# A graph-network and LSTM kernel on one core: the first chunk of the second block's graph layers in halves, with plain float32 aggregation

## What was changed

Both groups of the first chunk run in halves (before: only the first). Their normalised rows go as one plain float32 array `s_t` to TensorE and are multiplied once with a float32 copy of the adjacency, `adj_f`, in place of three products of heads and tails; VectorE's tails of these rows are gone. ScalarE makes the upper rows with the rectifier included. The transposes back to rows of groups 2 to 5 are placed anew among the steps of the first chunk, the transposes of the last LSTM weights go to other banks (`LSTM_BANK`), and the copy of the last group's `z2` on ScalarE comes after the first batchnorms. `whole(g)` translates a group's number into the counts of the semaphores. Cut to its core:

```diff
+        adj_f = at("adj_f", [P, TT, N], F32, AT_S + 12 * KIB)
+        def whole(g):
+            return 2 * g + 2 if g < 2 else g + 3
+        LSTM_BANK = {4: 3, 5: 0, 6: 1}
 # GpSimd
-            for h in range(2):
+            for g, h in ((g, h) for g in range(2) for h in range(2)):
...
 # TensorE
-            for h in range(2):
-                pe.wait_ge(y_ready, h + 1)
+            for k, h in ((k, h) for k in range(2) for h in range(2)):
+                pe.wait_ge(y_ready, 2 * k + h + 1)
+                if (k, h) == (1, 1):
+                    pe.wait_ge(wl_done, 5)
...
-            pe.wait_ge(y_ready, 3)
-            pe.wait_ge(z2_sb, 2 + NG)
-            rows_again(1, 6)
-            pe.wait_ge(y_ready, 4)
-            pe.wait_ge(x1_ready, 2)
-            rows_again(0, 4)
-            pe.wait_ge(wl_done, NMAT)
-            pe.wait_ge(n_tail, FIRST_TAILS + 1)
-            aggregate(0, adj_hi, adj_lo, agg2_ps, range(0, HB))
-            pe.wait_ge(y_ready, 5)
-            pe.wait_ge(x1_ready, 3)
-            rows_again(1, 6)
-            pe.wait_ge(n_tail, FIRST_TAILS + 2)
-            aggregate(0, adj_hi, adj_lo, agg2_ps, range(HB, GB))
+            def first_aggregate(k, h):
+                pe.wait_ge(n_act, FIRST_TILES + 2 * k + h + 1)
+                pe.wait_ge(n_head, FIRST_TILES + 2 * k + h + 1)
+                for b in range(h * HB, (h + 1) * HB):
+                    for m in range(TT):
+                        rows = slice((m * GB + b) * D, (m * GB + b + 1) * D)
+                        last = pe.matmul(ps[:, 2 * k + h, (b % 2) * N:(b % 2 + 1) * N], s_t[:, k, rows], adj_f[:, m, :],
+                                         start=m == 0 and b % 2 == 0, stop=m == TT - 1, skip_group_check=True)
+                last.then_inc(agg2_ps, 1)
+            def rows_first(g, bank):
+                pe.wait_ge(y_ready, whole(g))
+                rows_again(g % 2, bank)
...
             def write_whole(k):
-                pe.wait_ge(x1_ready, 4 + k)
...
+            pe.wait_ge(z2_sb, 2 + NG)
+            rows_first(2, 6)
+            pe.wait_ge(x1_ready, 2)
             write_whole(0)
+            pe.wait_ge(wl_done, 6)
+            first_aggregate(0, 0)
+            pe.wait_ge(wl_done, NMAT)
+            first_aggregate(0, 1)
+            first_aggregate(1, 0)
             first_weights(0, 0)
-            rows_ahead(0, 0)
-            aggregate_rows(0, 1)
+            pe.wait_ge(agg2_tail, 2)
+            rows_first(3, 0)
+            first_aggregate(1, 1)
+            pe.wait_ge(x1_ready, whole(2))
             write_whole(1)
-            second_weights(0, 0, True)
+            second_weights(0, 0, 3)
             first_weights(0, 1)
-            rows_ahead(0, 1)
+            pe.wait_ge(agg2_tail, 4)
+            rows_first(4, 2)
             second_aggregate(0, 0)
-            second_weights(0, 1, True)
+            pe.wait_ge(u_tail, 2)
+            rows_first(5, 0)
+            second_weights(0, 1, 4)
+            pe.wait_ge(x1_ready, whole(5))
             aggregate_rows(1, 0)
             second_aggregate(0, 1)
 # ScalarE
-            lstm_head(4, ps[:, 0, :])
-            act.wait_ge(last_stats, 2)
-            act.activation(z2[:, NG - 1, :], both(6), ACT.Copy).then_inc(z2_sb, 1)
+            for n in range(CHUNKS, NMAT):
+                lstm_head(n, ps[:, LSTM_BANK[n], :])
...
+            def first_rows(k, h):
+                n = 2 * k + h
+                tiles = s_t[:, k, :].rearrange("p (t b d) -> p t b d", t=TT, b=GB)
+                act.wait_ge(stat_ready, FIRST_STATS + n + 1)
                 for b in range(h * HB, (h + 1) * HB):
                     m = GB + b
-                    last = act.activation(normed2[:, 0, 1, b, :], x_row[:, b, 1, :], ACT.Identity,
-                                          bias=shift[:, 0, m:m + 1], scale=rstd[:, 0, m:m + 1])
+                    last = act.activation(tiles[:, 1, b, :], x_row[:, k * GB + b, 1, :], ACT.Relu,
+                                          bias=shift[:, k, m:m + 1], scale=rstd[:, k, m:m + 1])
                 last.then_inc(n_act, 1)
...
+                act.wait_ge(n_ready, FIRST_TILES + n + 1)
+                act.activation(tiles[:, 0, h * HB:(h + 1) * HB, :], normed2[:, k, 0, h * HB:(h + 1) * HB, :],
+                               ACT.Relu).then_inc(n_head, 1)
+            for k in range(2):
+                for h in range(2):
+                    first_batchnormed(k, h)
+            act.wait_ge(last_stats, 2)
+            act.activation(z2[:, NG - 1, :], both(6), ACT.Copy).then_inc(z2_sb, 1)
+            batchnormed(1, 0)
+            first_rows(0, 0)
+            seed_1(0, 0)
+            first_rows(0, 1)
+            batchnormed(1, 1)
+            first_aggregated_head(0, 0)
+            first_rows(1, 0)
+            first_aggregated_head(0, 1)
+            first_rows(1, 1)
+            first_aggregated_head(1, 0)
+            first_weights_out(0, 0)
             batchnormed(2, 0)
...
 # VectorE
+            dve.tensor_copy(adj_f[:, :, :], adj_t[:, :, :])
...
+            lstm_tail(CHUNKS - 1, ps[:, CHUNKS - 1, :])
             second_out(CHUNKS - 1, 0)
-            lstm_tail(CHUNKS - 1, ps[:, CHUNKS - 1, :])
...
-            for h in range(2):
-                first_half_group(h)
-            for n in range(5, NMAT):
-                lstm_tail(n, ps[:, n % 4, :])
-            first_half_tail(0)
-            add_rows(0, 1, 6)
-            dve.wait_ge(x1_ready, 3)
-            row_stats(0, 1)
-            first_half_tail(1)
-            add_rows(1, 0, 4)
-            aggregated_tail(0, 0)
-            add_rows(1, 1, 6)
-            rows_tail(normed2, FIRST_TILES + 2, 1)
-            add_rows(2, 0, 0)
+            first_half_group(0, 0)
+            first_half_group(0, 1)
+            lstm_tail(6, ps[:, LSTM_BANK[6], :])
+            first_half_group(1, 0)
+            first_half_group(1, 1)
+            first_aggregated_tail(0, 0)
+            first_aggregated_tail(0, 1)
+            add_rows(1, 0, 6)
             next_stats(1, 0)
-            aggregated_tail(0, 1)
+            add_rows(1, 1, 0)
+            first_aggregated_tail(1, 0)
+            first_aggregated_tail(1, 1)
             second_weights_tail(0, 0)
-            add_rows(2, 1, 2)
             next_stats(1, 1)
-            rows_tail(normed2, FIRST_TILES + 3, 0)
+            add_rows(2, 0, 2)
+            rows_tail(normed2, FIRST_TILES + whole(2) - 1, 0)
+            add_rows(2, 1, 0)
             layers_tail(0, 0)
...
```

More of the change, by code:

```diff
@@ L455, in _ @@
             root(2, bnt[:, 1, 0:1], bnt[:, 0, 0:1])
-            for h in range(2):
-                v, less_mean = (half_rows(lnt[:, 0, t, :], h) for t in (4, 5))
-                root_, shift_ = half_rows(rstd[:, 0, :], h), half_rows(shift[:, 0, :], h)
-                pool.wait_ge(st_ready, FIRST_STATS + h + 1)
+            for g, h in ((g, h) for g in range(2) for h in range(2)):
+                v, less_mean = (half_rows(lnt[:, g, t, :], h) for t in (4, 5))
+                root_, shift_ = half_rows(rstd[:, g, :], h), half_rows(shift[:, g, :], h)
+                pool.wait_ge(st_ready, FIRST_STATS + 2 * g + h + 1)
                 link(pool.tensor_tensor(root_, v, minus_half, ALU.pow))
                 pool.tensor_tensor(shift_, less_mean, root_, ALU.mult).then_inc(stat_ready, 1)
-                pool.wait_ge(stat_ready, FIRST_STATS + h + 1)
-                pool.wait_ge(y_ready, 2)
+                pool.wait_ge(stat_ready, FIRST_STATS + 2 * g + h + 1)
+                pool.wait_ge(y_ready, whole(g))
                 for b in range(h * HB, (h + 1) * HB):
-                    last = pool.tensor_scalar(normed2[:, 0, 0, b, :], x_row[:, b, 0, :],
-                                              rstd[:, 0, b:b + 1], shift[:, 0, b:b + 1], ALU.mult, ALU.add)
+                    last = pool.tensor_scalar(normed2[:, g, 0, b, :], x_row[:, g * GB + b, 0, :],
+                                              rstd[:, g, b:b + 1], shift[:, g, b:b + 1], ALU.mult, ALU.add)
                 last.then_inc(n_ready, 1)
-            for g in range(1, NG):
+            for g in range(2, NG):
                 k = g % 2
-                layernorm_stats(FIRST_STATS + g + 1, lnst[:, k, :, :], [lnt[:, k, t, :] for t in range(6)], rstd[:, k, :], shift[:, k, :],
-                                FIRST_TILES + g if g > 1 else 0)
-                normalise(normed2, FIRST_TILES + g + 1, g, rstd[:, k, :], shift[:, k, :], FIRST_TAILS + g)
+                layernorm_stats(FIRST_STATS + whole(g) - 1, lnst[:, k, :, :], [lnt[:, k, t, :] for t in range(6)],
+                                rstd[:, k, :], shift[:, k, :], FIRST_TILES + whole(g - 2))
+                normalise(normed2, FIRST_TILES + whole(g - 2) + 1, g, rstd[:, k, :], shift[:, k, :],
+                          FIRST_TAILS + g - 3 if g >= 4 else 0)
         @block.tensor
@@ L597, in transpose_lstm @@
                     for q in range(GATES):
```

(120 more changed lines are left out.)

7 lines of the change are left out of this document (removed).

## What the kernel has to compute

```python
def L0(features, A, W1, b1, g1, be1, W2, b2, g2, be2):        # first block
    A_norm = A + eye(n)
    deg = sum(A_norm, 0) + sum(A_norm, 1) - diagonal(A_norm)
    A_hat = A_norm * rsqrt(deg)[:, None] * rsqrt(deg)[None, :]
    h = relu(batchnorm(einsum('nm,bmd->bnd', A_hat, features) @ W1.T + b1, g1, be1))
    return batchnorm(h @ W2.T + b2, g2, be2)                   # over all graphs and nodes

def L1(x, adj, Wg0, bg0, Wg1, bg1, Wih, Whh, bih, bhh):        # second block
    h = relu(einsum('ts,bsh->bth', adj, x @ Wg0 + bg0))        # graph layer 1
    h = relu(einsum('ts,bsh->bth', adj, h @ Wg1 + bg1))        # graph layer 2
    for p in 1, 2, 3, 4:                                       # an LSTM over windows of p nodes
        last = lstm_last(Wih[p-1], Whh[p-1], bih[p-1], bhh[p-1], windows(h, p))
        h[:, last node of each window] = last
    return h

x = x + L0(relu(layernorm(x)), adj, ...)
x = x + L1(relu(layernorm(x)), adj, ...)
```

## Baseline

| | |
|---|---|
| time, median of 3 runs | 457.42 us (457.41 to 457.55) |
| the profiled execution's own time | 455.98 us |
| its span in the profile | 454.2 us |
| busy: TensorE / VectorE / ScalarE / GpSimd | 426.2 / 348.9 / 316.0 / 91.4 us |
| second batchnorm of the first block known | at 102.1 us |
| both graph layers of the first chunk's second group end on TensorE | at 141 us |
| graph layers of all groups end | at 196.6 us |

### Its profile

One profiled execution on the slowest core, in us unless ns is written; L12 is line 12 of the kernel. 1 busy time (PEld: TensorE's weight loads), 2 busy tenths in 40 slices (PEclk: granted clock), 3 DMA queues, 4 the chain that ended last, 5 costly groups with the idle time before them and its releaser, 6 DMA issues.

```text
span 454.2 us, 6481 instructions
## 1 busy us (share of the span) xinstructions
PE 426.2 (94%) x2273; PEld 360.3 (79%) x2273; DVE 348.9 (77%) x747; ACT 316.0 (70%) x529; POOL 91.4 (20%) x194
## 2 busy tenths in 40 slices
PE   4999987987799999999899999999999999999994
PEld 3767873446698989887688888899999898888783
DVE  6997976788677765459999877777868886867575
ACT  3876848918696888779989776757766656454453
POOL 4999200004579952000000000000000000000000
PEclk9999999996999999999999999999999999999997
DMA  7900000000000000000000000000000010111103
GB/s 251 320 23 1 1 0 1 0 1 0 0 1 2 1 2 1 0 1 0 1 1 2 0 0 1 0 1 1 2 0 25 23 48 0 48 31 41 46 25 92
DMA packets 17301, 11.30 MB, mean 25 GB/s; under 512 B 587, under 2 KB 17142, under 8 KB 17270
## 3 DMA queue, kind: packets, MB, share of 16 engines
q1 hardware_dynamic: 17270, 10.90, 8.2%
HBM read 6.71 MB, written 4.19 MB: 24 GB/s over the span
## 4 chain that ended last, share of the span: by engine, by line
PE 71%; DVE 11%; POOL 7%; ACT 7%; issue 2%; DMA 1%; ACTq 0%; POOLq 0%; DVEq 0%
PE ps L479 20%; PE ps L480 20%; PE ps L481 20%; PE ps L613 5%; POOL normed L419 3%; PE ps L697 2%; PE ps L503 1%; POOL lnt L447 1%; PE ps L815 1%; DVE lnst L1214 1%; DVE h_lo L1566 1%; DVE gate L1659 1%; DVE gate L1546 1%; DVE lnst L1249 1%; DVE st L1305 1%
## 5 line engine op out<-in xcount | busy, mean ns | idle before, releaser
L1043 ACT ACTIVATE gate<-ps,lbias 128x512 f32<-128x512 f32 (+2 forms) x248 | 144.7, 656 | 69.5 <-PE ps L481 66.8
L479 PE MATMUL ps<-h_hi,wl_hi 128*128 128x512 f32 (+3 forms) x256 | 94.5, 369 | 1.3 <-DVE h_lo L1566 1.3
L480 PE MATMUL ps<-h_lo,wl_hi 128*128 128x512 f32 (+3 forms) x256 | 93.9, 367 | 0.0
L481 PE MATMUL ps<-h_hi,wl_lo 128*128 128x512 f32 (+3 forms) x256 | 93.7, 366 | 0.0
L479 PEld LDWEIGHTS ps<-h_hi,wl_hi 128*128 128x128 f32 x256 | 48.4, 189 | 9.7 <-DVE h_lo L1566 2.0
L1661 DVE TENSOR_TENSOR gate<-gate 128x512 f32<-128x512 f32 (+2 forms) x35 | 21.3, 610 | 42.5 <-ACT gate L1043 42.5
L481 PEld LDWEIGHTS ps<-h_hi,wl_lo 128*128 128x128 f32 x256 | 48.4, 189 | 6.9
L480 PEld LDWEIGHTS ps<-h_lo,wl_hi 128*128 128x128 f32 x256 | 48.3, 189 | 6.2
L479 PE MATMUL ps<-mid_hi,wl_hi 128*128 128x512 f32 (+3 forms) x148 | 53.2, 359 | 0.0
L481 PE MATMUL ps<-mid_hi,wl_lo 128*128 128x512 f32 (+3 forms) x148 | 52.2, 353 | 0.0
L480 PE MATMUL ps<-mid_lo,wl_hi 128*128 128x512 f32 (+3 forms) x148 | 52.2, 352 | 0.0
(11 more groups left out here) (192 smaller groups left out, 926.7 us busy)
## 6 DMA issues: line engine op xcount, KB each, us to landing
out_dram<-x_row SPq DMA_DIRECT2D x16, 256.0 KB, 2.3
x_row<-in_x_dram SPq DMA_DIRECT2D x3, 1024.0 KB, 11.2
raw_l<-in_L_gnn_Wih_dram SPq DMA_DIRECT2D x4, 256.0 KB, 6.0
raw_l<-in_L_gnn_Whh_dram SPq DMA_DIRECT2D x3, 256.0 KB, 4.9
x_row<-in_x_dram SPq DMA_DIRECT2D x2, 256.0 KB, 3.5
x_row<-in_x_dram SPq DMA_DIRECT2D x1, 512.0 KB, 5.3
raw_a<-in_adj_dram SPq DMA_DIRECT2D x1, 256.0 KB, 2.6
raw<-in_L_gnn_W_dram SPq DMA_DIRECT2D x2, 128.0 KB, 7.3
```

The source lines that it names most:

```text
L479: pe.matmul(dst, w_hi, m_hi, start=start, stop=False, skip_group_check=True)
L480: pe.matmul(dst, w_hi, m_lo, start=False, stop=False, skip_group_check=True)
L481: return pe.matmul(dst, w_lo, m_hi, start=False, stop=stop, skip_group_check=True)
L1043: act.activation(gate[:, u % SLOTS, f, 0:cols], ps[:, bank_of(u, f), 0:cols], ACT.Tanh if f == 2 else ACT.Sigmoid, bias=lbias[:, col:col + ...
```

## A guess before measuring

A cross-engine chain was taken to bound the first chunk up to its second weights, then TensorE. Second weights near 122 instead of 126.12 us, less 1 us transposes, left 3.2; less 0.2 for clock, 3 us net: 454.4 us, between 452.0 and 457.6.

## On the chip

Faster: a run takes 1.2% less time than it did.

The changed kernel took 451.15 us (median of 4 runs, 450.98 to 453.83) against 457.42 us (a fourth run of the kernel before took 456.72 us): 6.27 us less, a ratio of 0.988 with a 95% interval of 0.9842 to 0.9918. The profiled execution took 451.18 us, its span is 449.3 us. Against the profile of before (455.98 us, span 454.2 us) that is 4.8 us by time and 4.9 us by span; the other 1.4 us are not in this pair of traces.

What follows compares the result with a forecast made beforehand.

Steps and rivals of the forecast that it cites:

- A chain across engines bounds the kernel there, and TensorE afterwards: Second batchnorm to first chunk's second weights: a cross-engine chain binds, TensorE idling 3.9 us; then TensorE until graph layers end.
- Plain products save TensorE 1.2 us a group: Second group's aggregation: three products took 3 us, eight plain ones 1.8 us, saving about 2.4 us for two groups.
- the forecast's ceiling of some 6 us: First chunk: removed TensorE idle time of 3.9 us plus about 2.4 us of saved products, at most some 6 us.
- The second weights start near 122 us: First chunk: VectorE's halves end near 113 us, last half aggregated near 117 to 119, second weights near 122, not 126.12.
- One group's transposes are still owed, 1 us: After the second weights start, TensorE still owes one group's transposes, about 1 us, leaving 3.2 us of gain.
- The stretch at half clock costs 0.2 us more: Around 110 to 115 us: half clock may last longer since TensorE has less early work; 0.2 us taken off.
- The forecast's way to a slower kernel: Serial halves and bank-seed waits idle TensorE, half clock past 120 us, weights cost double: 459 us; chance of slower 0.13.

## Review

### Why the gain was larger than the forecast

The forecast was 3.0 us less, 454.4 us, between 452.0 and 457.6 us; measured were 6.27 us less, 451.15 us, of which 4.9 us show in the traces.

The main cause: the chain from the second batchnorm to the aggregation of the first chunk's second group became shorter by two cuts, and TensorE, which waited for it, came 4.98 us sooner to the second weights, the products with the second graph layer's weights (121.14 instead of 126.12 us). One cut is that the second group runs in halves, the other that the rows go as plain float32, without heads, tails and three products. The cuts are of similar size. With heads, tails and three products put back alone, the graph-layer stretch (from the last products of the first block to the last eviction of the graph layers) was 1.93 us longer than in the changed kernel; with the second group handled whole again alone, 2.59 us longer; the kernel before was 4.88 us longer than the changed one. If the two losses may be added, they make 4.5 us, and some 0.4 us are left for the new order of rows and the earlier batchnorm; these two were not undone alone, and a kernel with only them was not run, so their share is not shown.

Step by step:

- **"A chain across engines bounds the kernel there, and TensorE afterwards": right.** Between the first transposes and the second weights TensorE's idle time fell from 5.19 us (0.39 + 0.90 + 0.81 + 1.63 + 1.46) to 1.65 us (0.93 + 0.72), and the distance won there was nearly all there at the end of the graph layers (196.66 and 191.73 us). The two waits that are left end on ScalarE, not on VectorE.
- **"Plain products save TensorE 1.2 us a group": wrong in sign.** The forecast read 16 records as two groups; each plain float32 product leaves two records, and they are one. At full clock the plain products of a group took 124.23 - 120.89 = 3.34 us (in the kernel with the second group whole), the three products of heads and tails 125.65 - 122.68 = 2.97 us before. In the chain of the changed kernel the four plain products of a half took 1.73 us, 0.43 us each, against 0.12 us for a single-pass product of the same 256 columns. The Trainium skill says in "FP8 and Floating Point Precision", section "TensorE Precision Notes", that true FP32 takes 4 passes through the array. By that rule the ratio would be 4, and the trace comes near it with 0.43 / 0.12 = 3.6. The error raised the forecast's ceiling of some 6 us, but not its sum. Plain float32 pays elsewhere: with heads and tails back, VectorE has four tails of about 0.75 us more, and TensorE waited 1.04 and 1.71 us for two of them.
- **"The second weights start near 122 us": short by 0.9 us.** They started at 121.14 us. The way there went as forecast: VectorE was done with its four halves at 113.0 us (forecast 113), the rows of the last half were ready at 116.2 us, and its aggregation began at 118.95 us (forecast 117 to 119), when TensorE came to it. From there it took 2.19 us to the second weights, where the forecast left 3 us or more. Some 0.28 us had been won earlier, at the second batchnorm: one tail of an LSTM weight on VectorE, 0.67 us, which stood ahead of the last statistics, was moved into an earlier wait (first transposes at 102.75 instead of 103.03 us). The forecast had no term for that.
- **"One group's transposes are still owed, 1 us": right at first, but given back.** At the second weights of the second group the advance was 133.23 - 129.24 = 3.99 us. At those of the third it was 147.08 - 142.26 = 4.82 us, 0.68 us of it since TensorE's wait for rows from VectorE was gone. That wait stood in the trace of before, and the sum left it out.
- **"The stretch at half clock costs 0.2 us more": wrong in sign, and it hardly matters.** It ended near 111 instead of 115 us, and TensorE spent 6.8 us at half clock instead of 10.2. With two products put into an idle wait of TensorE in the kernel before, this time fell to 6.8 us as well, and the graph-layer stretch took 101.07 instead of 101.11 us: TensorE waited longer for VectorE by what it had gained. In the changed kernel the same products brought 0.23 us. The forecast's way to a slower kernel (TensorE idle for longer and at half clock past 120 us) did not come about either.

So the step that failed is the sum: 3.0 us net became 4.9 us, by 0.9 us at the second weights, 0.8 us of the transposes given back and 0.2 us of clock. (Its own terms give 126.12 - 122 - 1 = 3.1 us where it wrote 3.2 before the clock, which changes nothing.) These 1.9 us alone would have put the time at 452.5 us, inside the range.

The rest of the measured 6.27 us, some 1.4 us, lies outside the stretch that the change touches, and hangs on which executions were measured. When both kernels ran again, the stretch took 101.02 and 96.24 us, as in the first traces (101.11 and 96.23), while the medians differed by 3.30 us (ratio 0.9917, 0.9897 to 0.9936). The times of each kernel lie mostly near two values: in the first pair three of four executions of the kernel before took 457.4 to 457.6 us and three of four of the changed one 451.0 to 451.2; in the second pair 16 of 23 of the kernel before took 456.3 to 457.0 us and three of four of the changed one 453.3 to 453.6. So the first pair set the longer times of one kernel against the shorter of the other, and the second pair the reverse. What separates the two values stays open. One cause of longer executions is in a trace: the kernel before took 459.27 us when TensorE was granted 0.61 and 0.71 of its clock between 70 and 75 and between 75 and 80 us, where the other trace shows 1.00, and its first block ended 3.3 us later. Which executions get such a spell stays open too.

### What to carry to other kernels

Where engines hand a group from one to the next, look whether the group that still goes whole can be split too, and take out conversions that stand in that chain: here either alone, with the new order of rows, brought some 2 to 3 us and both together nearly 5, though the plain products cost TensorE more than the split ones. Count how many records one product leaves before a row is divided by its count. And carry a forecast on past the changed stretch to the next wait in the trace: a debt of work can be paid there by a wait that goes away. Where the medians of two kernels move by more than the traces do, compare a stretch between the same two events in several traces: here it repeated within 0.1 us, while the difference of the medians went from 6.27 to 3.30 us.

### What the runs showed of the hardware that was not expected

A spell at half clock cost next to nothing where TensorE waited for another engine anyhow: 3.4 us less of it changed the stretch by 0.04 us in the kernel before and by 0.23 us in the changed one. Where TensorE was the engine that is waited for, it cost in full. In the kernel before, the products from 71 us to the last eight of the first block took 24.13 us at a granted clock of 1.00. They took 27.20 us, 3.07 us more, in one execution with 6.8 us at half clock, of which about 6.2 us fell on these products. In the kernel with the second group whole, where 3.4 us were at half clock between 72 and 75.4 us, they took 97.22 - 71.39 = 25.83 us, 1.70 us more. Each time that is half of the time at half clock.

A plain float32 product left two records in the profile, and took 0.43 us where a single-pass product of the same 256 columns took 0.12 us.
